# Moving the evacuation and gating of the up products from ScalarE and GpSimd to VectorE

### What does this kernel compute?

```python
s = silu(x @ w_gate.T)                        # x: 2048 x 1024, w_gate: 2752 x 1024
_, idx = top_k(-abs(s), 2752 // 2)            # per token: the smaller half of the magnitudes
s[rows, idx] = 0.0
s = s * (x @ w_up.T)
y = s @ w_down.T
x = x + layernorm(y)
```

### What does the change do?

In the up phase VectorE now evacuates each product: one `scalar_tensor_tensor` reads the PSUM bank, multiplies by the unscale and by the gate's rows in `s_stage`, and writes `stage`. It stands at the head of VectorE's step k, ahead of the search. ScalarE no longer evacuates in this phase, and GpSimd no longer multiplies; it waits for the quad's last bank and issues the store. The loads that waited for GpSimd's product wait for the quad's last bank as well.

```diff
--- before.py
+++ after.py
@@ -257,7 +257,7 @@
         wd_hi, wd_lo, wd_stored = sem("wd_hi"), sem("wd_lo"), sem("wd_stored")
         mm_done, bank_free = sems("mm_done", BT), sems("bank_free", BT)
         stored = sems("stored", 2)
-        stage_full, su_done = sems("stage_full", 2), sem("su_done")
+        stage_full = sems("stage_full", 2)
         s_full = sems("s_full", 2)
         cand_ready = sems("cand_ready", 2)
         act_count = sem("act_count")
@@ -372,7 +372,7 @@
             def s_stage_in(k):
                 c, tq = QUADS[4 * NCH + k]
                 if k >= 2:
-                    sp.wait_ge(su_done, k - 1)
+                    sp.wait_ge(bank_free[BT - 1], 4 * NCH + k - 1)
                 sp.dma_start(s_stage[k % 2],
                              s_dram[BT * tq:BT * (tq + 1)].rearrange("t p (c n) -> p t c n", c=NCH)[:, :, c - NCH, :])\
                     .then_inc(stage_full[k % 2], 16)
@@ -410,7 +410,7 @@
 
                     sp.wait_ge(mm_done[BT - 1], 8 * NCH - 3 * (1 - n))
                     if n:
-                        sp.wait_ge(su_done, 4 * NCH)
+                        sp.wait_ge(bank_free[BT - 1], 8 * NCH)
                 else:
                     bb, m = divmod(load - 2, N_LOADS)
                     if m < 4:
@@ -504,8 +504,7 @@
 
             def stage_out(k):
                 c, tq = QUADS[k]
-                if c < NCH:
-                    pool.wait_ge(bank_free[BT - 1], k + 1)
+                pool.wait_ge(bank_free[BT - 1], k + 1)
                 dst, cc = (s_dram, c) if c < NCH else (su_dram, c - NCH)
                 pool.dma_start(dst[BT * tq:BT * (tq + 1)].rearrange("t p (c n) -> p t c n", c=NCH)[:, :, cc, :],
                                stage[k % 2]).then_inc(stored[k % 2], 16)
@@ -521,10 +520,6 @@
                 stage_out(k)
 
             for k in range(4 * NCH):
-                pool.wait_ge(bank_free[BT - 1], 4 * NCH + k + 1)
-                pool.wait_ge(stage_full[k % 2], 16 * (k // 2 + 1))
-                nc.gpsimd.tensor_tensor(stage[k % 2], stage[k % 2], s_stage[k % 2], ALU.mult).then_inc(su_done, 1)
-                pool.wait_ge(su_done, k + 1)
                 stage_out(4 * NCH + k)
 
             for b in range(NB):
@@ -596,7 +591,7 @@
                 if u == 0 and k >= 2:
                     act.wait_ge(stored[k % 2], 16 * (k // 2))
                 act.wait_ge(mm_done[u], k + 1)
-                nc.scalar.activation(stage[k % 2][:, u, :], PS[:, 4 + u, 0:CW], ACT.Silu if j < NCH else ACT.Copy,
+                nc.scalar.activation(stage[k % 2][:, u, :], PS[:, 4 + u, 0:CW], ACT.Silu,
                                      scale=un[:, j:j + 1]).then_inc(bank_free[u], 1)
 
             def count(q, j, junk):
@@ -646,7 +641,6 @@
 
             for k in range(16 * NCH):
                 c, t = divmod(k, 16)
-                evacuate(4 * NCH + k // BT, k % BT)
                 if k == 0:
                     unit_high(N_UNITS - 1)
                 for pair in range(2):
@@ -999,9 +993,20 @@
                 at = (slice(8 * part, 8 * part + n), slice(t * P, (t + 1) * P))
                 low(tp_h(b, t, part), hT[:, 1, at[0], at[1]], hT[:, 0, at[0], at[1]], n)
 
+            def evacuate_up(k, u):
+                j, _ = QUADS[k]
+                if u == 0:
+                    dve.wait_ge(stored[k % 2], 16 * (k // 2))
+                    dve.wait_ge(stage_full[k % 2], 16 * (k // 2 - 2 * NCH + 1))
+                dve.wait_ge(mm_done[u], k + 1)
+                nc.vector.scalar_tensor_tensor(out=stage[k % 2][:, u, :], in0=PS[:, 4 + u, 0:CW], scalar=un[:, j:j + 1],
+                                               in1=s_stage[k % 2][:, u, :], op0=ALU.mult, op1=ALU.mult)\
+                    .then_inc(bank_free[u], 1)
+
 
             for k in range(16 * NCH):
                 c, t = divmod(k, 16)
+                evacuate_up(4 * NCH + k // BT, k % BT)
                 for pair in range(2):
                     if k == UP_STEPS[pair][0]:
                         start_pair(pair, 0)
```

### What did one profiled run look like?

One profiled execution on the slowest core, in us unless ns is written; L12 is line 12 of the kernel. 1 busy time (PEld: TensorE's weight loads), 2 busy tenths in 40 slices (PEclk: granted clock), 3 DMA queues, 4 the chain that ended last, 5 costly groups with the idle time before them and its releaser, 6 DMA issues.

```text
span 2943.9 us, 45318 instructions
## 1 busy us (share of the span) xinstructions
PE 2842.5 (97%) x19848; PEld 1967.4 (67%) x19848; DVE 2031.8 (69%) x2766; ACT 1263.9 (43%) x1289; POOL 218.1 (7%) x201
## 2 busy tenths in 40 slices
PE   7999999899889999999999999999999999999998
PEld 5666666566556786446898544899744589854477
DVE  7668777789779685888788598878589884221102
ACT  4333434785674462456354436626244642011100
POOL 1000000223223100000000000000000000000000
PEclk9999999999999999999999999999999999999999
DMA  5566776645545534332343333243424224223232
GB/s 205 157 239 235 255 249 224 244 163 194 186 153 212 198 114 166 131 119 104 155 158 136 152 129 120 98 175 129 192 86 153 108 111 173 83 101 115 86 118 97
DMA packets 83110, 458.04 MB, mean 156 GB/s; under 512 B 6880, under 2 KB 29664, under 8 KB 57056
## 3 DMA queue, kind: packets, MB, share of 16 engines
q1 hardware_dynamic: 66016, 393.27, 36.8%
q0 software_dynamic: 16896, 61.87, 5.5%
HBM read 347.11 MB, written 108.00 MB: 155 GB/s over the span
## 4 chain that ended last, share of the span: by engine, by line
PE 80%; DVE 9%; DMA 5%; ACT 3%; issue 2%; POOL 1%; SPq 0%; ACTq 0%; DVEq 0%; POOLq 0%
PE psum L1170 77%; DMA wgu_dram<-weights 2%; PE psum L1160 2%; DVE search_rows L933 1%; ACT y_rows L605 1%; DMA su_dram<-y_rows 1%; DMA search_rows<-s_dram 1%; DMA rows<-in_wg_a 1%; DVE weights L817 1%; DVE junk L933 1%; DVE rows L870 1%; DVE rows L886 1%; DVE rows L871 1%; DVE weights L878 0%; DVE rows L878 0%
## 5 line engine op out<-in xcount | busy, mean ns | idle before, releaser
L1170 PE MATMUL psum<-weights,transposed 128*128 128x256 f16 (+2 forms) x14592 | 1850.9, 290 | 27.4 <-ACT y_rows L599 19.9
L1170 PEld LDWEIGHTS psum<-weights,transposed 128*128 128x128 f16 (+1 forms) x14592 | 1435.8, 99 | 430.7 <-ACT y_rows L599 21.3
L1170 PE MATMUL psum<-transposed,weights 128*128 128x512 f16 (+1 forms) x4608 | 922.1, 364 | 23.3 <-DVE transposed L794 13.7
L1170 PEld LDWEIGHTS psum<-transposed,weights 128*128 128x128 f16 x4608 | 454.0, 99 | 489.2 <-issue 24.6
L605 ACT ACTIVATE junk<-search_rows,candidates 128x2752 uint8<-128x2752 f32 x192 | 496.0, 2583 | 242.5 <-DVE candidates L943 205.1
L933 DVE TENSOR_SCALAR_CACHE_REDUCE junk<-search_rows,candidates 128x2752 uint8<-128x2752 f32 x186 | 572.3, 3077 | 4.5
L1084 DVE SCALAR_TENSOR_TENSOR y_rows<-psum,hb_scales,y_rows 128x512 f32<-128x512 f32 x88 | 66.0, 750 | 310.1 <-PE psum L1170 310.0
L599 ACT ACTIVATE y_rows<-psum,unscales 128x344 f32<-128x344 f32 x256 | 134.9, 541 | 255.4 <-PE psum L1170 248.4
L605 ACT ACTIVATE y_rows<-search_rows,candidates 128x2752 uint8<-128x2752 f32 x64 | 165.4, 2584 | 66.8 <-DVE candidates L943 44.6
L933 DVE TENSOR_SCALAR_CACHE_REDUCE search_rows<-search_rows,candidates 128x2752 uint8<-128x2752 f32 x62 | 190.8, 3077 | 1.8
L702 ACT ACTIVATE y_rows<-psum,unscales 128x512 f32<-128x512 f32 x88 | 59.6, 677 | 299.4 <-PE psum L1170 299.4
(11 more groups left out here) (115 smaller groups left out, 1460.9 us busy)
## 6 DMA issues: line engine op xcount, KB each, us to landing
weights<-wgu_dram SPq DMA_DIRECT2D x44, 2048.0 KB, 8.0
weights<-wda_dram SPq DMA_DIRECT2D x16, 2816.0 KB, 11.0
weights<-wdb_dram SPq DMA_DIRECT2D x16, 2816.0 KB, 9.5
s_dram<-y_rows POOLq DMA_DIRECT2D x32, 688.0 KB, 7.8
search_rows<-s_dram SPq DMA_DIRECT2D x16, 1376.0 KB, 8.1
weights<-s_dram SPq DMA_DIRECT2D x32, 688.0 KB, 4.9
su_dram<-y_rows POOLq DMA_DIRECT2D x32, 688.0 KB, 7.3
rows<-su_dram SPq DMA_DIRECT2D x16, 1376.0 KB, 11.1
```

Source lines behind the costliest of these rows:

```text
L1170: last = nc.tensor.matmul(PS[:, 4 + bank, at:at + width], lhs(hx, hw, kb, m), rhs(hx, hw, kb, m), start=n == 0, stop=n == 3 * blocks - 1)
```

### What were the times without the change?

| | |
|---|---|
| time, median of 3 | 2948.87 us (2943.77 to 2952.8) |
| profiled execution | 2945.67 us, span 2943.9 us |
| TensorE (PE) matmuls | 2842.5 us, 97% of the span |
| VectorE (DVE) | 2031.8 us, 69% |
| ScalarE (ACT) | 1263.9 us, 43% |
| GpSimd (POOL) | 218.1 us, 7% |

### Did it help?

Run time stayed within half a per cent, up by 0.24%.

The changed kernel takes 2952.42 us (median of 19 runs, 2947.32 to 2956.21) against 2944.84 us for the kernel before in the same comparison (median of 19, 2940.35 to 2952.8). The ratio is 1.0024, with a 95% interval from 1.0017 to 1.0031: slower by 7 us.

A forecast was written before the change was run, and what follows sets the result against it. VectorE was taken to bound the up phase, needing about 452 of 470 us. Terms +6, +11, +7 and -3 us gave about +21 us: 2970 us predicted, between 2944 and 3000; slower 0.68, within 0.3% 0.17, faster 0.15.

The forecast's parts named there:

- what comes back when GpSimd stops multiplying: Up phase, VectorE: the 4408 ns mask operation falls towards 3085 ns, its neighbours alike, together near 9 us.
- busy 452 of 470 us: Up phase, VectorE: 391.5 us busy, plus 70 us of evacuations, less near 9 us, leaving little for its waits.
- A stall read as VectorE's own: Second stretch of the up phase: TensorE's 22.6 of 170 us idle already shows it held while VectorE makes a mask.
- a loss of 6, 11 and 7 us in the three stretches of the phase: Up phase, about 530 to 1000 us, in stretches of 170, 170 and 130 us: +6, +11 and +7 us.
- The cost of an evacuation: VectorE, up phase: 0.55 us for 344 columns, from a 750 ns row over 512; 128 of them, 70 us in all.
- the wait for ScalarE's counts: VectorE, up phase: 28.9 us of waits, shortened because ScalarE is freer; no size given for the shortening.
- the direction at the phase's end: End of the up phase: -3 us, as GpSimd's last product (3.11 us) leaves the chain before the last store.
- the stall while VectorE makes masks: Up phase: while VectorE makes a mask, some 17 us without a break, no bank is freed, which holds TensorE.

### Why was the prediction wrong?

The forecast was slower, and slower it was, inside the range given. The size failed: about 21 us forecast, 7 us measured (ratio 1.0024, from 1.0017 to 1.0031).

**The main cause.** The outcome is the difference of two larger effects. GpSimd's multiplications had been holding VectorE's operations: with them left out of the old kernel, ScalarE still evacuating, the time falls from 2945.1 us (the old kernel in the same comparison) to 2926.8, by 18.3 (interval 15 to 25). With the evacuations then moved to VectorE, which is the changed kernel, it is 2952.4 us, 25.6 more. What is left is the measured 7.

**The step that failed: what comes back when GpSimd stops multiplying.** The forecast put it at near 9 us of VectorE's time, read from a few mask operations, and 3 us at the end of the phase of the up products. So VectorE was to gain 61 us of work, 70 less 9, and to be busy 452 of 470 us; it was busy 419. By the sum of its groups in the phase it gained 36 us (431 to 467): the evacuations added 70 and 34 came back. The same 34 us go when the multiplications alone are left out. Half of them (16.8 us) is an operation that the forecast did not look at, the smallest of the kernel: the update of a candidate, one element per partition, 0.21 us alone and up to 2.98 us when a pass of GpSimd ran beside it. 124 of them took 38.2 us before and 21.4 after. The other half is the mask operations and those on the rows behind them, 16 us where 9 were forecast.

The masks were worth more time than the updates. With the updates rewritten to read one tensor none of them was held (262 to 274 ns each), and the old kernel fell by 4 us, to 2940.8. TensorE's longest wait, 12.0 us behind two masks near 700 us, was then still 11.7 us; with the multiplications left out it was 2.0, because three operations of these masks took 8.5 us less and the next rows were loaded that much earlier. That the pass costs by holding VectorE, and not by delaying the stores, was tested: with the store issued first and the pass kept, the kernel took 2944.6 us, level with before (2944.3).

The Trainium skill, "SBUF — State Buffer", section "Who interferes with whom", says that a VectorE instruction with two inputs in SBUF contends with a GpSimd instruction that reads SBUF, and that the form of tensor_scalar that also writes its accumulator is not among those that take the shared ports. The trace agrees: the updates and a mask operation (4408 to 3084 ns) were held, the counts were not (3077 and 3070 ns), and neither were the updates that read one tensor (at most 274 ns). The measured 3 us for a one-element operation is a hold for the rest of the other's pass.

**A stall read as VectorE's own.** TensorE's 22.6 us of idle time between 700 and 870 us was taken as a sign that VectorE had no room left. In good part it was GpSimd's doing: with the multiplication left out, TensorE's busy time there rose from 147.4 to 159.3 us. The forecast was a loss of 6, 11 and 7 us in the three stretches of the phase, terms that it did not work out from rows. Measured between matmuls that do the same work in both kernels, the parts of the phase came out at +7.0, -4.2 and +3.8 us. That the first is near the forecast is luck: it comes from the wait told next, not from VectorE's new work.

**A wait that the forecast did not have.** The fused evacuation needs the gate's rows before it can empty the first bank. They come from memory into a buffer that the last weight unit holds until its store is done, so VectorE stood 18.2 us and TensorE 13.2 us at the start of the phase. Loading the first quad's rows earlier into a free buffer brought the kernel from 2952.4 to 2945.9 us; about 5 of the 13.2 us returned as a wait for ScalarE's sums.

**What was right.** The cost of an evacuation (0.55 us estimated, 0.57 measured); the wait for ScalarE's counts, which shrank from 28.9 to 3.1 us; the direction at the phase's end, 3 us shorter, of which a wait of TensorE of 1.75 us is shown to be gone; and the stall while VectorE makes masks: with three evacuations placed inside each mask the changed kernel took 2946.2 us, 6.3 less.

**What stays open.** Of the 26 us that the evacuations cost, 6.6 and 6.3 are shown by taking away the wait at the start and the mask stalls, each alone. The two were not tried together, and the other 13 us are put down to VectorE's longer chain by argument only. Of the 18 us from GpSimd's pass about 4 are shown to come from the updates, with a rewritten form that is itself longer; that some 10 lie behind the two masks is read from TensorE's waits in one profile of each kernel, and no run frees the masks alone.

### What carries over to other kernels?

When a change takes work off an engine that shares something with another, look at the spread of all of that other engine's operations, the short ones too: a median of 214 ns with a longest of 2983 is a hold. Then price each hold by what stands behind it: freeing the updates of 16.8 us of holds was worth about 4 us of time, and 8.5 us of holds on two masks stood ahead of a load and a TensorE wait of 12.0 us, which fell to 2.0. When two operations are fused, list what the fused one must wait for: a load that only the second needed now stands ahead of the first, here with full banks behind it. And a busy share near full on a helper engine says little until it is known how much of the busy time is holding.

### What did the runs show that was not expected?

A pass of GpSimd over each quad (3.35 us in the mean) cost 18 us in the old kernel, and one put back into the changed kernel (2.77 us, multiplying by ones) about 4. The traces show a reason in which operation of VectorE ran beside it: behind ScalarE's evacuations it began at any point of VectorE's loop and held updates up to 2.98 us; behind VectorE's own evacuation it began with VectorE's 3.07 us count, which is not held, in 17 of 32 passes, and the updates kept their 215 ns. Behind its wait of 9.07 us TensorE also ran slower: 72 matmuls took 13.55 us where 96 took 14.16 us ahead of the wait, and the granted clock has a mean of 0.86 from 700 to 750 us of the changed kernel, so part of that stretch ran at the lower level of 1.2 GHz, against 1.00, the full 2.4 GHz, from 600 to 650 us, where TensorE was busy throughout.
